# Softmax by rows in a graph transformer's attention layer, and the PSUM banks divided anew among three chains

## What was changed

Chain c's scores are made once, by rows, straight from qk_part, with three matmuls of 32 rows a tile, those of two heads in turn. VectorE masks, scales and negates a tile into SBUF and finds its extreme in the same instruction; ScalarE takes the exponential there with that bias and sums the row. TensorE transposes the probabilities ("across"), ScalarE copies them to SBUF, and the product with v follows. A block is four heads by 256 queries, four blocks a graph. The second score matmul, the mask's matmul, the matmuls with ones, the maxima's way and all stacking DMAs are gone. Chain b has one bank in place of two and chain c four in place of three. New counts weave the steps, and AHEAD has each engine take the first steps of each chain for the next graph at the end of a turn, with one turn more in front. The removed functions stand above; of the added lines the core is:

```diff
+    def near(k, pair):
+        for r in range(2):
+            n = 4 * pair + 2 * r
+            out += [("pe", "near", (k, pair, r))]
+            for m in (n, n + 1):
+                out += [("dve", "near_max", (k, m)), ("act", "prob", (k, m))]
+    for k in range(BLOCKS):
+        for half in range(2):
+            for h in range(G):
+                s += across(k, half, h)
+                if half and h % 2 and k + 1 < BLOCKS:
+                    s += near(k + 1, h // 2)
+            s += [("pe", "pv", (k, half))]
...
+AHEAD = {"pe": {"a": 13, "b": 3, "c": 18}, "dve": {"a": 4, "b": 6, "c": 14}, "act": {"a": 5, "b": 4, "c": 7},
+         "pool": {"a": 1, "b": 4, "c": 2}, "sp": {"a": 0, "b": 1, "c": 1}}
...
-        BANKS = {"a": 3, "b": 2, "c": 3}
+        BANKS = {"a": 3, "b": 1, "c": 4}
...
+                return [(0, (step, "brow")), (0, (step, "arow"))]
+            return [(0, (step,) + args)]
...
+                return [(None, (step,) + args + (w,)) for w in (0, 1)]
+            if step == "pv":
+                return [(3, ("ctx", args[0] // 2))] if args[0] % 2 == 0 and args[1] == 0 else []
...
-        ROTATE = {"a": 2, "b": 2, "c": 2}
+        ROTATE = {"a": 2, "b": 1, "c": 3}
...
+            def c_prob(b, k, m):
+                act.wait_ge(*after("c_near_max", b, k * 2 * G + m + 1))
+                act.activation(y_p[:, m, :], y_p[:, m, :], ACT.Exp, bias=y_negmax[:, k, m:m + 1], scale=-1.0,
+                               accum_out=y_sums[:, g, 2 * (k % 2) + r, h:h + 1]).then_inc(S["c_prob"], 1)
+            def c_crossed(b, k, half, h):
+                act.wait_ge(*filled("c", b, "across", k, half, h))
+                if h == 0:
+                    act.wait_ge(*after("c_pv", b, 2 * k + half))
+                act.activation(y_pt[:, h, :], bank_at("c", "across", k, half, h)[:, :], ACT.Copy).then_inc(S["c_crossed"], 1)
...
+            def c_near(b, k, pair, r):
+                for q, kk in ((0, 2), (0, 3), (1, 2)):
+                    for w in (0, 1):
+                        rows_of = slice(DH * (2 * pair + w), DH * (2 * pair + w + 1))
+                        last = pe.matmul(bank_at("c", "near", k, pair, r, w)[:, :], qk_part[rows_of, q, i * P:(i + 1) * P],
+                                         qk_part[rows_of, kk, :], start=(q == 0 and kk == 2), stop=(q == 1))
+            def c_across(b, k, half, h):
+                m = 4 * (h // 2) + h % 2
+                for j in (0, 1):
+                    for r in (0, 1):
+                        at = (2 * half + j) * P
+                        last = pe.transpose(bank_at("c", "across", k, half, h)[:, (2 * j + r) * P:(2 * j + r + 1) * P],
+                                            y_p[:, m + 2 * r, at:at + P], ident[:, :])
+            def c_pv(b, k, half):
+                pe.wait_ge(*after("c_crossed", b, cross_tile(k, half, G - 1) + 1))
+                for j in (0, 1):
+                    for h in range(G):
+                        d = (g * G + h) * DH
+                        last = pe.matmul(into[DH * h:DH * (h + 1), :], y_v[:, 2 * half + j, d:d + DH],
+                                         y_pt[:, h, 2 * j * P:2 * (j + 1) * P], start=(half == 0 and j == 0),
+                                         stop=(half == 1 and j == 1))
...
+                dve.tensor_tensor_reduce(y_p[:, m, :], mask_n[:, 2 * (k % 2) + r, :], bank_at("c", "near", k, pair, r, w)[:, :],
+                                         -SCALE, -LOWEST, ALU.add, ALU.min, y_negmax[:, k, m:m + 1])\
```

More of the change, by code:

```diff
@@ L19 @@
 XRING = 6
-YRING = 4
-QRING = 4
 LAG = {"a": 0, "b": 1, "c": 2}
@@ L85, in b_steps @@
     for i in range(NI):
[L86 to L89, removed]
+        s += [("pe", "pv", (i,)), ("dve", "recip", (i,)), ("act", "elu_exp", (i,)), ("dve", "elu", (i,))]
     for c in range(2):
@@ L121, in qk @@
         return out
[L123 to L130, removed]
-        return out
[L133 to L138, removed]
@@ L140, in c_steps, with across @@
-    PAIRS = NG * G // 2
-    s += qk(0) + stack(0) + stack(1) + stack(2) + stack(3)
+    def near(k, pair):
+        out = []
+        for r in range(2):
[3 more added lines that the diff above has]
+                out += [("dve", "near_max", (k, m)), ("act", "prob", (k, m))]
+        return out
+    def across(k, half, h):
+        return [("pe", "across", (k, half, h)), ("act", "crossed", (k, half, h))]
+    BLOCKS = 2 * NG
@@ L142, in c_steps @@
+    s += qk(0)
     for p in range(2):
         s += [("pe", "v", (p,)), ("act", "v_copy", (p,))]
[L144 to L160, removed]
+    s += near(0, 0) + near(0, 1)
@@ L161, in c_steps @@
+    for k in range(BLOCKS):
[5 more added lines that the diff above has]
+            s += [("pe", "pv", (k, half))]
+        if k % 2 == 0 and k // 2 + 1 < NG:
+            s += qk(k // 2 + 1)
+        if k % 2:
+            g = k // 2
+            s += [("dve", "recip", (g,)), ("pe", "recip_rows", (g,)), ("dve", "weigh", (g,))]
     for p in range(2):
@@ L172, in c_steps @@
     return s + [("sp", "store", ())]
-RUNS = {
[6 rows of a table removed]
-    "dve": [1, 0, 1, 1, 1, 1, 0, 1, 0, 2, 1, 2, 0, 3, 8, 1, 0, 2, 1, 0, 1, 0, 1, 1, 0, 1, 1, 0, 1, 2, 1, 0, 2,
[4 rows of a table removed]
-    "act": [2, 0, 1, 1, 1, 2, 3, 1, 1, 0, 2, 2, 1, 0, 1, 3, 1, 0, 5, 0, 1, 1, 2, 0, 2, 0, 1, 1, 0, 6, 0, 1, 0,
[3 rows of a table removed]
-    "pool": [1, 0, 2, 0, 4, 0, 8, 1, 0, 2, 2, 0, 2, 2, 0, 4, 0, 1, 0, 5],
+AHEAD = {
+    "pe": {"a": 13, "b": 3, "c": 18},
+    "dve": {"a": 4, "b": 6, "c": 14},
+    "act": {"a": 5, "b": 4, "c": 7},
+    "pool": {"a": 1, "b": 4, "c": 2},
+    "sp": {"a": 0, "b": 1, "c": 1},
+}
+RUNS = {
[5 rows of a table added]
+    "dve": [0, 2, 0, 1, 0, 4, 1, 2, 2, 1, 0, 2, 2, 1, 2, 2, 1, 0, 2, 2, 0, 1, 0, 4, 12, 0, 2, 1, 1, 3, 0, 1, 1,
[3 rows of a table added]
+    "act": [0, 0, 2, 2, 1, 4, 1, 0, 3, 2, 0, 3, 0, 1, 2, 4, 0, 5, 1, 1, 0, 2, 0, 3, 2, 0, 5, 0, 1, 0, 1, 0, 3,
[4 rows of a table added]
+    "pool": [5, 1, 0, 3, 1, 0, 1, 1, 0, 1, 2, 0, 6, 4, 1, 0, 1, 2, 1, 4],
+    "sp": [1, 1, 1],
 }
 def engine_order(chains, engine):
-    left = {c: [(c,) + step for step in steps if step[0] == engine] for c, steps in chains.items()}
+    left = {c: [] for c in chains}
+    for c, steps in chains.items():
+        own, n = [step for step in steps if step[0] == engine], AHEAD[engine][c]
+        left[c] = [(c, 0) + step for step in own[n:]] + [(c, 1) + step for step in own[:n]]
     order = []
@@ L215, in gnn_stack_kernel @@
     NG = HEADS2 // G
-    PAIRS = HEADS2 // 2
+    BLOCKS = 2 * NG
     SCALE = float(DH) ** -0.5
@@ L320, in gnn_stack_kernel @@
         full_sem = {c: [sem(f"{c}_bank{i}_full") for i in range(n)] for c, n in BANKS.items()}
-        s_stack = [sem(f"c_stack_slot{i}_filled") for i in range(QRING)]
-        STACKED = 6 * 16
         def after(name, b, n):
@@ L367, in gnn_stack_kernel, with near_tile, cross_tile @@
             USE[chain_], TOTAL[chain_] = uses(chain_, bank_of_)
-        def far_tile(h, k):
-            return (h // 2) * 2 * NI + 2 * k + h % 2
+        def near_tile(k, pair, r, w):
+            return k * 2 * G + 4 * pair + 2 * r + w
+        def cross_tile(k, half, h):
+            return (2 * k + half) * G + h
         def wh2_count(h, i):
@@ L388, in gnn_stack_kernel @@
             "c": {"turn": lambda n, c: ("c_lo", 2 * n + c + 1), "qk": lambda g, t: ("c_qk_lo", 2 * g + t + 1),
-                  "v": lambda p: ("c_v", p + 1), "near": lambda h, i: ("c_near_max", h * NI + i + 1),
-                  "max_turn": lambda p: ("c_max_lo", p + 1), "far": lambda h, k: ("c_far_prob", far_tile(h, k) + 1),
-                  "far_out": lambda p: ("c_far_out", p + 1), "sum_turn": lambda g: ("c_frecip", 2 * g + 2),
+                  "v": lambda p: ("c_v", p + 1), "near": lambda *tile: ("c_near_max", near_tile(*tile) + 1),
+                  "across": lambda *tile: ("c_crossed", cross_tile(*tile) + 1), "ctx": lambda g: ("c_ctx", g + 1),
                   "recip_rows": lambda g: ("c_ctx", g + 1), "o_proj": lambda p: ("c_o", p + 1),
@@ L425, in gnn_stack_kernel @@
         block = ctx.enter_context(nc.Block())
-        FIRST, LAST = LAG["c"] + 1, B - 1
+        EARLY = max(ahead["a"] for ahead in AHEAD.values()) > 0
+        FIRST, LAST = LAG["c"] + 1, B - 1 - EARLY
         def turns(engine, steps, name):
@@ L433, in run @@
             def run(turn):
[L434 to L440, removed]
+                for chain, ahead, e, step, args in order:
+                    graph = turn - LAG[chain] + ahead
+                    loaded = graph + 1 if step.startswith("next_") else graph
+                    if not isinstance(turn, int) or 0 <= graph and loaded < B:
+                        steps[chain + "_" + step](loaded, *args)
+            for t in range(-1 if EARLY else 0, FIRST):
                 run(t)
@@ L494, in b_reload @@
                 sp.dma_start(b_tile[:, :, :], x_v[b]).then_inc(S["b_reloaded"], 16)
[L496 to L510, removed]
```

(179 more changed lines are left out.)

44 lines of the change are left out of this document (16 added, 28 removed), and 25 rows, old and new, of the table RUNS.

## The program it belongs to

```python
scores = jnp.einsum('bhqd,bhkd->bhqk', q, k) * scale      # 8 heads, 512 x 512 each, 32 features
mask = (adj == 0)[None, None, :, :]
scores = jnp.where(mask, -jnp.inf, scores)
attn = jax.nn.softmax(scores, axis=-1)
out = jnp.einsum('bhqk,bhkd->bhqd', attn, v)
```

## The kernel as it stood

| what | before |
|---|---|
| median of three runs | 3280.78 us (3280.47 to 3280.88) |
| the profiled execution's own time | 3275.81 us |
| its span | 3274.0 us, 48101 instructions |
| PE (TensorE matmul) busy | 2679.2 us, 82% |
| DVE (VectorE) busy | 1875.1 us, 57% |
| ACT (ScalarE) busy | 1365.2 us, 42% |
| POOL (GpSimd) busy | 690.7 us, 21% |
| from 1400 to 2200 us, 800 us of the steady loop | PE busy 692.63, DVE 492.14, ACT 355.00, POOL 182.63 us; granted clock 0.94 |
| from 3000 to 3274 us, the end | PE busy 185.36 us, granted clock 0.77 |

### One profiled run, no edit

The page is one execution under the profiler, slowest core; times in us unless marked ns, Lnnn a source line. Parts: engine busy times, 40 slices in busy tenths (PEclk is TensorE's granted clock), DMA queues, the critical chain, the costliest instruction groups (busy, mean ns, idle before and its releaser), DMA issues.

```text
span 3274.0 us, 48101 instructions
## 1 busy us (share of the span) xinstructions
PE 2679.2 (82%) x15179; PEld 2000.2 (61%) x15300; DVE 1875.1 (57%) x5359; ACT 1365.2 (42%) x2633; POOL 690.7 (21%) x554
## 2 busy tenths in 40 slices
PE   1577898989889798879989888978979898897757
PEld 1465667675666667566766657666766757674433
DVE  4445656565666666566666656666565656564332
ACT  1233454534444453544445453444445344442322
POOL 0213122221212221221212222121222223120110
PEclk9889999999999898999989998999989999997867
DMA  3000101111010101101010110101010110101010
GB/s 117 1 7 7 37 17 34 26 28 27 14 41 20 37 17 34 27 13 41 14 37 17 34 27 23 31 15 37 17 41 19 34 27 8 39 14 30 18 35 17
DMA packets 73391, 88.31 MB, mean 27 GB/s; under 512 B 15616, under 2 KB 47360, under 8 KB 73088
## 3 DMA queue, kind: packets, MB, share of 16 engines
q1 hardware_dynamic: 73088, 84.60, 9.7%
HBM read 25.30 MB, written 8.39 MB: 10 GB/s over the span
## 4 chain that ended last, share of the span: by engine, by line
issue 49%; PE 24%; POOL 13%; DVE 7%; ACT 3%; SPq 1%; DMA 1%; POOLq 0%; DVEq 0%; another core or an unknown queue 0%; ACTq 0%
PE a_bank L815 8%; POOL xp L552 5%; PE c_bank L420 3%; PE a_bank L420 2%; PE c_bank L1030 2%; POOL bp L578 1%; POOL bp L557 1%; POOL o_x L573 1%; POOL y_x L589 1%; PE c_bank L951 1%; POOL b_norm_t L545 1%; PE c_bank L1008 1%; POOL o_x L563 1%; SPq L504 1%; ACT b_tile L681 1%
## 5 line engine op out<-in xcount | busy, mean ns | idle before, releaser
L815 PE MATMUL a_bank<-whx,xp 128*128 128x259 f32 x2048 | 537.5, 409 | 61.9 <-DVE wh L1230 28.1
L1325 DVE CUSTOM_DVE_ANT_0 c_bank<-mask_n,c_bank 128x512 f32<-128x512 bf16 x512 | 352.1, 698 | 409.5 <-PE c_bank L951 406.8
L552 POOL TENSOR_TENSOR xp<-xp,mask_t 128x512 f32<-128x512 f32 x256 | 293.2, 1162 | 1320.9 <-DVE xp L1207 1320.9
L815 PEld LDWEIGHTS a_bank<-whx,xp 128*128 128x128 f32 x2048 | 401.8, 203 | 153.8 <-DVE wh L1230 32.9
L734 ACT ACTIVATE yp<-c_bank 128x512 f32<-128x512 f32 x512 | 298.1, 594 | 399.8 <-PE c_bank L967 204.6
L951 PE MATMUL c_bank<-ks,qs 96*128 96x512 f32 x512 | 267.6, 541 | 117.8 <-DMA ks<-qk_part 103.1
L420 PE MATMUL a_bank<-wo_hi,a_fr 128*128 128x258 f32 x1024 | 253.2, 327 | 47.7 <-DVE a_fr L1168 42.1
L965 PE MATMUL c_bank<-qs,ks 98*128 98x512 f32 x512 | 254.4, 508 | 30.2 <-DMA qs<-negm 11.9
L981 PE MATMUL c_bank<-yp,ones 128*32 128x512 f32 x1024 | 260.8, 607 | 4.7 <-issue 4.7
L982 PE MATMUL c_bank<-yp,y_v 128*32 128x512 f32 x1024 | 260.9, 607 | 0.0
L951 PEld LDWEIGHTS c_bank<-ks,qs 96*128 96x128 f32 x512 | 101.1, 206 | 236.4 <-DMA ks<-qk_part 84.7
(11 more groups left out here) (215 smaller groups left out, 5441.9 us busy)
## 6 DMA issues: line engine op xcount, KB each, us to landing
qs<-qk_part SPq DMA_DIRECT2D x384, 64.0 KB, 2.0
ks<-qk_part SPq DMA_DIRECT2D x384, 64.0 KB, 2.0
x_in<-in_x_dram SPq DMA_DIRECT2D x16, 512.0 KB, 3.8
b_tile<-in_x_dram SPq DMA_DIRECT2D x16, 512.0 KB, 3.8
out_dram<-y_x SPq DMA_DIRECT2D x16, 512.0 KB, 2.9
qs<-negm SPq DMA_DIRECT2D x256, 2.0 KB
whx<-in_w_heads_dram SPq DMA_DIRECT2D x2, 512.0 KB, 4.3
yp<-in_adj_dram SPq DMA_DIRECT2D x1, 1024.0 KB, 8.3
```

What stands on the lines that cost most here:

```text
L552: pool.tensor_tensor(xp[:, n % XRING, :], xp[:, n % XRING, :], mask_t[:, j, :], ALU.add)\
L815: last = pe.matmul(bank_at("a", "pv", h, i)[:, 0:D + 3], t, whx[:, j, h, 0:D + 3], start=(j == 0), stop=(j == NI - 1))
L1325: dve.tensor_tensor_reduce(tile[:, :], mask_n[:, i, :], tile[:, :], 1.0, LOWEST, ALU.add, ALU.max, max_t[:, (h // 2) % 2, (h % 2) * NI + i ...
```

## On the chip

Change in run time: -7.1%.

The changed kernel takes 3047.28 us (median of four runs, 3042.76 to 3051.22) against 3280.62 us: a ratio of 0.9288, 95% interval 0.9272 to 0.9305, 233 us less.

What follows compares the result with a forecast made beforehand. TensorE was taken to bound the steady loop, busy 692.63 of 800 us. The terms summed as 3281 - 149 (overlapped work) - 40 (DMA waits) + 20 (extra turn) = 3112, set to 3130 us for partial overlap, range 2980 to 3310.

Steps and rivals of the forecast that it cites:

- The DMAs: Stacking DMAs in chain c: TensorE's wait for them, 103.1 us in total, goes away; 40 us credited, since new waits arise elsewhere.
- The overlap on the rows: Chain c's score matmuls: two heads on different array rows overlap, 149 us gained in all; without overlap, 35 us lost.
- TensorE's work on a graph in the last layers: Chain c on TensorE: 41.6 us a graph before, 32.3 after if rows overlap, 43.8 if not; 149 us in all.
- The extra turn at the front: One more turn at the kernel's start, claimed to cost about 20 us.
- ScalarE: Some 512 added copies at about 0.6 us, 300 us, bring it to about half busy, still under TensorE.
- One bank for the middle chain: Chain b's single bank, with fuller ScalarE, eats the DMA gain and 30 us more; without overlap 3345 us; slower 0.19.

## Looking back

### Why the prediction was right, and where its sizes were off

The prediction said 3130 us, 2980 to 3310, faster with 0.76; it came to 3047. The main cause of the 233 us is twofold, and neither half is enough: the DMAs that fed the old scores are gone (alone worth 162 us), and the small matmuls of two heads overlap in TensorE (worth 182 us, without which the rewrite does more work than the old kernel). Both mechanisms were foreseen. That the number was only 83 us off is in part luck: two terms were missed in opposite directions, the DMAs at 40 for 162 and TensorE's work at 149 for some 70. These 70 are what the rest of the change adds once the DMAs are gone (3117.6 to 3047.3); how the 233 split depends on which part is taken away first.

- **The DMAs.** The old kernel without the DMAs that stack queries and keys, and with all its matmuls, took 3117.6 us, 162 less. The prediction saw their waits (103 us) and credited 40, since others would take their place. That was the largest miss: a mis-sized term, 40 for 162. In that run nothing took their place: in the whole span TensorE waited 480.5 us in place of 594.8, 114 less, as much as the profile had put down to these DMAs (103.1 and 11.9). And each wait cost more than its length: in the old kernel 5 us of standstill were followed by 6 us of matmuls at a granted clock of 0.52. With the DMAs gone TensorE worked 274 us at the lower clock level and not 354, and the same matmuls took 44 us less; half of the 80 us is 40 of these.
- **The overlap on the rows.** With both heads' score matmuls put on the same 32 rows, the new kernel took 3229.1 us, 182 more. The prediction had reasoned from matmuls on different columns, which start together, that rows would do so too, and put the difference at 184 us (from 35 lost to 149 gained). The mechanism and the difference were right, the level was not. If time at the lower clock level is counted by half, TensorE's work came to 2502 us in the old kernel, 2590 with both heads on the same rows and 2423 in the new one: 88 us more, and not 35, without the overlap, and 79 less, and not 149, with it. Without the overlap the new kernel is only 51 us faster than the old, and 112 slower than the old without its DMAs.
- **TensorE's work on a graph in the last layers** is where the 149 was too large. It was put at 41.6 us before and 32.3 after. By the new trace it is 36.0: a score tile takes 0.445 us, and not 0.36, since two overlapped matmuls take 0.30 us together where one alone takes 0.26; and the product with v takes 8.0, not 7.0. Over 16 graphs these 3.7 us are 59 of the 70 us between 149 and 79. Busy time fell by 65 us and not by 79, as more of it fell to the lower clock (383 us and not 354).
- **The extra turn at the front**, put at 20 us: nothing. The first input transpose is at 64.5 us before and after, and the new kernel without working ahead took 3043.3 us, the same. Nor does working ahead explain the gain: the old kernel with its first normalisation taken ahead gained 14 us, since most of the 7.0 us that TensorE had waited in each turn for the input it then waited for the middle chain's scores (6.1).
- **ScalarE** went from 42% to 53% busy and stayed under TensorE, as said. What its copies of the transposed probabilities add to TensorE's waits is 39.8 us for a bank to come free and 17.8 for the copies themselves. TensorE's wait for the last layers' normalised input, which ScalarE also writes, grew from 21.1 to 76.0 us; no run shows whether ScalarE's load or the new order is the cause.
- **One bank for the middle chain**, in the prediction part of the way to a slower kernel: 22 us of TensorE's waits can be put down to it at the row broadcasts. It wasn't tried alone.
- **The end**, which the prediction left out, gave 85 of the 225 us of the two profiled spans. There the last layers' chain has less and less beside it. Without the DMAs alone the end was 35 us shorter, and with both heads on the same rows 45; the overlap gives the other 40.

On rows, the Trainium skill, "TensorE: Matmul & The Clock Gate", section "Why this matters for your kernels", says that matmuls of 32 rows run at the same time if each lies on its own group of rows, and gives 3.07 times for four. Here two heads gave 1.58 / 0.89 = 1.8 times: the trace agrees for two, and no run here shows four.

### What to carry to other kernels

Price a wait of the busiest engine by taking it away, not by its length in the profile: behind a standstill of some microseconds TensorE ran at half clock, and waits of about 115 us were worth 155 to 162. The other way round, without working ahead the new kernel waited 32 us more and took no longer, since 84 us less of its work fell to the lower clock. So beside the waits, add up how long TensorE works at the lower clock. Before giving TensorE more and smaller matmuls, see that their rows differ: with the same number of instructions, both heads on the same 32 rows cost 182 us. And moving one early step ahead gains little while the next chain's start stands right behind it.

### What the runs showed that was not expected

- Three matmuls on one head's rows followed in the program by three on the other's still ran two at a time from the first moment (two running in each 0.05 us of the step's start), and the kernel took 3050.6 us against 3047.3: which rows they use matters, their order within a step did not. The Trainium skill, "TensorE: Matmul & The Clock Gate", section "Step-by-step: what each phase is for", says that only weight loads are pulled ahead and matmuls stay in program order; the records of this run don't look like that. The time speaks against it too. With all six on the same rows they start 0.23 to 0.34 us apart, the third 0.57 us behind the first. If in this run, too, three on one head's rows followed each other so, and the other head's three started in program order behind them, the six would take about 1.35 us (an estimate from those starts); the median of the 256 steps is 0.90. Which of the two conditions doesn't hold stays open, and so does whether the starts in the records are exact.
- A gap of 3.0 us on TensorE in the changed kernel, which the profile puts down to issue, is also followed by the lower clock. Stretches up to the gap, the gap, behind it, and later, columns as above:

```profile
1585.00:1594.60 9.60, 9.59 (x79) 7.82 (x77) 4.95 (x18) 6.79 (x18) 0.00 (x0) 1.00 0.02 5
1594.60:1597.60 3.00, 0.01 (x1) 0.01 (x1) 0.67 (x4) 0.39 (x1) 0.00 (x0) 1.00 0.00 0
1597.60:1605.00 7.40, 7.40 (x30) 6.18 (x31) 2.07 (x7) 4.06 (x11) 0.00 (x0) 0.54 0.01 3
1605.00:1615.00 10.00, 10.00 (x77) 7.64 (x75) 7.54 (x26) 4.22 (x11) 0.00 (x0) 1.00 0.01 2
```

The clock goes from 1.00 to 0.54 for 7.4 us and back. Such a gap comes once in most turns (27.6 us in nine of the ten steady turns) and is the largest wait left there beside the 4.1 us for c's normalised input.
